# Attention of the second layer: one of four value products issued ahead of the first score tile

### What is the reference?

```python
B, N, D = x.shape                                    # 2, 1024, 256
h = film(rmsnorm(x, norm1_w), cond, film1_w, film1_b)
Q = h @ q_w + q_b
K = h @ k_w + k_b
V = h @ v_w + v_b
scores = jnp.einsum('bnd,bmd->bnm', Q, K) * D ** (-0.5)
attn = jax.nn.softmax(scores, axis=-1)
out = jnp.einsum('bnm,bmd->bnd', attn, V)
x = x_in + (out @ proj_w + proj_b)
```

### What was edited?

The list of jobs for the stage "att" begins with value product 0, then score tiles 0 and 1, then value products 1 to 3. All engines follow the new order, for both batch entries. The number and the size of the instructions stay, and so does the order of the jobs that use the banks of PA, since score tiles use none of them.

```diff
 def attention(stage):
 
     if stage == "att":
-        jobs = [("s", 0), ("s", 1)] + [("v", j) for j in range(TWO)]
+        jobs = [("v", 0), ("s", 0), ("s", 1)] + [("v", j) for j in range(1, TWO)]
         for t in range(NT - 1):
             jobs += [("t", t)] + [("s", t + 2)] * (t + 2 < NT) + [("o", t - 2)] * (t >= 2)
         return jobs
```

### Where does the old version spend its time?

One profiled execution on the slowest core, in us unless ns is written; L12 is line 12 of the kernel. 1 busy time (PEld: TensorE's weight loads), 2 busy tenths in 40 slices (PEclk: granted clock), 3 DMA queues, 4 the chain that ended last, 5 costly groups with the idle time before them and its releaser, 6 DMA issues.

```text
span 924.4 us, 13211 instructions
## 1 busy us (share of the span) xinstructions
PE 853.0 (92%) x4966; PEld 528.4 (57%) x4966; DVE 683.3 (74%) x1187; ACT 430.1 (47%) x760; POOL 225.7 (24%) x384
## 2 busy tenths in 40 slices
PE   3699799999999999999988979999999999999993
PEld 0267588995896799888763444333333343334342
DVE  6777677766653857763824888999999999999376
ACT  1020233214333235233322217888887888888760
POOL 1723112220200300310210360134323233333411
PEclk9779899999999999999997998999999999999997
DMA  9433300011000000000177730042342505000111
GB/s 325 177 99 131 102 38 2 1 46 50 1 1 1 1 1 1 1 1 1 69 159 189 205 135 1 18 84 55 59 71 37 88 21 88 20 26 25 26 46 45
DMA packets 27838, 56.60 MB, mean 61 GB/s; under 512 B 6970, under 2 KB 14636, under 8 KB 27518
## 3 DMA queue, kind: packets, MB, share of 16 engines
q1 hardware_dynamic: 21056, 43.62, 18.1%
q0 software_dynamic: 6720, 12.15, 4.5%
HBM read 38.48 MB, written 14.91 MB: 58 GB/s over the span
## 4 chain that ended last, share of the span: by engine, by line
PE 84%; DVE 7%; ACT 3%; DMA 3%; issue 2%; POOL 1%; SPq 0%; DVEq 0%; ACTq 0%
PE PA L1309 14%; PE PA L1320 14%; PE PA L1094 9%; PE PD L1116 9%; PE PA L1046 6%; PE PD L1291 6%; PE PA L1197 5%; PE PD L1167 5%; PE PA L1038 2%; PE PD L1376 2%; PE PD L960 2%; PE PD L1046 2%; PE PA L1178 1%; DVE ST L1504 1%; PE PA L1187 1%
## 5 line engine op out<-in xcount | busy, mean ns | idle before, releaser
L1821 DVE TENSOR_REDUCE NMX<-PD 128x2 f32<-128x1024 f32 x256 | 302.2, 1221 | 27.5 <-PE PD L1291 23.1
L943 ACT ACTIVATE R<-PA 128x512 f32<-128x512 f32 x512 | 266.9, 603 | 70.4 <-PE PA L1309 68.6
L1309 PE MATMUL PA<-STKR 50*128 50x512 f32 x512 | 184.8, 452 | 3.6 <-ACT R L943 2.5
L1309 PEld LDWEIGHTS PA<-STKR 50*128 50x128 f32 x512 | 82.8, 187 | 151.2 <-ACT R L943 140.6
L1291 PE MATMUL PD<-STKR 48*128 48x512 f32 x512 | 149.1, 454 | 8.1 <-DMA STKR<-qk_terms 4.2
L879 ACT ACTIVATE R<-PA,VEC 128x512 f32<-128x512 f32 x64 | 43.8, 688 | 112.8 <-PE PA L1094 93.5
L1116 PE MATMUL PD<-WHR,HSR 128*128 128x256 f32 x512 | 95.1, 285 | 0.4 <-DVE HSR L1694 0.4
L1094 PE MATMUL PA<-XSR,WHR 128*128 128x512 f32 x256 | 81.9, 402 | 6.9 <-issue 5.3
L1116 PEld LDWEIGHTS PD<-WHR,HSR 128*128 128x128 f32 x512 | 82.2, 191 | 5.6 <-issue 1.5
L1291 PEld LDWEIGHTS PD<-STKR 48*128 48x128 f32 x512 | 61.2, 187 | 34.0 <-issue 14.1
L1116 PE MATMUL PD<-WLR,HSR 128*128 128x256 f32 x256 | 72.4, 283 | 0.0
(11 more groups left out here) (262 smaller groups left out, 1180.2 us busy)
## 6 DMA issues: line engine op xcount, KB each, us to landing
STKR<-qk_terms SPq DMA_DIRECT2D x32, 384.0 KB, 8.7
R<-in_l_w SPq DMA_DIRECT2D x8, 1024.0 KB, 5.7
W<-in_w SPq DMA_DIRECT2D x4, 1024.0 KB, 9.8
qk_terms<-PARTS SPq DMA_DIRECT2D x8, 512.0 KB, 3.2
qk_terms<-PARTS POOLq DMA_DIRECT2D x8, 512.0 KB, 3.9
R<-in_wcond SPq DMA_DIRECT2D x1, 3584.0 KB, 11.5
S<-row_reciprocals POOLq DMA_DIRECT2D x56, 64.0 KB, 2.1
X<-in_x SPq DMA_DIRECT2D x4, 512.0 KB, 13.9
```

What stands on the lines that cost most here:

```text
L943: act.activation(PB[:, n % 2, j, :], PA[:, e % NEB, :], ACT.Exp).then_inc(s_exp3, 1)
L1309: pe.matmul(PA[:, e % NEB, :], KS[rows, slot(gg), jj, kt * P:(kt + 1) * P], QS[rows, slot(gg), jj, c * HALF:(c + 1) * HALF], start=True, s ...
L1821: ve.tensor_reduce(out, PD[:, o:o + NROW, :], axis=AX_X, op=ALU.max, negate=True).then_inc(s_mred, 1)
```

### How fast was the old version?

| what | value |
|---|---|
| median of 3 runs | 924.55 us (924.38 to 925.51) |
| profiled execution | 927.46 us, span 924.4 us, mean granted TensorE clock 0.966 |
| busy over the span | PE 853.0 us (92%), DVE 683.3 (74%), ACT 430.1 (47%), POOL 225.7 (24%) |
| chain that ended last | PE 84%, DVE 7%, ACT 3%, DMA 3% |
| first entry: first score tile to first transposes | 226.26 to 238.73 us |
| second entry: the same | 302.92 to 315.41 us |
| granted clock | 1.00 from 200 to 450 us, 0.92 from 450 to 600, 0.98 behind |

### Did it help?

About level: a run takes 0.30% less time than it did.

The changed kernel takes 922.39 us against 925.23 us for the kernel before (medians of 20 runs each): a ratio of 0.9970, 95% interval 0.9963 to 0.9978, that is 2.8 us or 0.3% faster, with 2.0 to 3.4 us inside the interval. The profiled execution has a span of 919.2 us at a mean granted clock of 0.968 (before: 924.4 us, 0.966); TensorE's busy time is 851.0 us (before: 853.0 us).

A forecast was written before the change was run, and what follows sets the result against it. TensorE was taken to bound the kernel in both attention passes; 1.73 us (first entry) plus 0.5 us (second) made 2.2 us off 924.55 us, predicting 922.3 us, range 921.6 to 923.3.

The forecast's parts named there:

- The product fits into the wait whole: TensorE's waits of 1.66 and 1.56 us before the first score tile take the 1.73 us product nearly whole; tile start unchanged.
- First entry: 1.73 us are kept: First batch entry's attention: the first exponential is done at 231.9 us, long before the transposes, so all 1.73 us are kept.
- Second entry: about 0.5 us are kept: Second entry's first transposes: second half waits for the second product's bank, starting near 315.4 instead of 315.9 us.
- The rest of the program passes the gain on: Behind the attention the chain is TensorE work nearly throughout, so the 2.2 us gain passes on.
- The sum: Both entries' attention together: 1.73 + 0.5 = 2.2 us off 924.55 us.
- The clock: Between 450 and 600 us, grant averaging 0.92: another microsecond of reduced TensorE clock, counted only in the slower case.
- the case of a slower kernel: Product misses the wait, gaining nothing, and shifted work meets another microsecond of reduced clock: 925.6 us, chance 0.03.

### Why was the prediction right?

The forecast was a gain of 2.2 us, to 922.3 us; measured were 2.8 us (2.0 to 3.4), 922.39 us. That the time agrees to 0.1 us is in part luck: the forecast started from 924.55 us, a median of 3 runs, and over 20 runs the kernel before takes 925.23 us, 0.7 us more, while the gain came out 0.6 us larger. What the forecast found is the gain, to 0.6 us.

The main cause of the gain: one value product (the matmuls that make two of the eight row tiles of V), 1.73 us of TensorE work that needs nothing of K, fills the 1.66 and 1.56 us, one wait in each of the two batch entries, in which TensorE waited before its first score tile for VectorE to extract the last low half of K from PSUM. Moved to a place where it fills no wait (between the two score tiles) the same product gained nothing: 925.25 against 925.78 us, ratio 0.9996 (0.9986 to 1.0005).

- **The product fits into the wait whole.** It does. The first score tile starts 0.80 us behind the start of the last extraction of K, where it started at 0.90 us (first entry) and 0.80 us (second). The bank was free, and the extraction of K kept its pace.
- **First entry: 1.73 us are kept.** 1.80 us, from 14.17 to 12.37 us between the start of the last extraction of K and the third score tile. The 0.07 us more lie in the first score tile's start (0.90 to 0.80 us); why it was later by 0.10 us is open, as the second entry's tile started at 0.80 us behind an idle stretch too. With the edit in the first entry alone this stretch was 12.35 us.
- **Second entry: about 0.5 us are kept.** 0.62 us, from 14.08 to 13.46 us in the same stretch. The prediction had read that VectorE arrives late, behind the normalisation, and that the second half of the first transposes would then wait for the bank of product 1, whose extraction ends at the same time in either order. The trace after has that wait, 0.75 us, in front of that half, and the extraction ends at 312.34 us (311.65 + 0.69), 13.00 us behind the start of the last extraction of K; before it was 315.10 - 302.12 = 12.98 us. The half starts 0.05 us behind that end (312.39 us), where the forecast had it 0.3 us behind, and so 0.62 rather than 0.5 us are kept. With the normalisation moved out of VectorE's way the stretch fell from 13.46 to 12.35 us and the wait was gone, so this step is shown, not only argued.
- **The rest of the program passes the gain on.** From the third score tile of the second entry to the next MLP's first turn of its input the lead goes from 3.40 to 3.34 us (356.15 against 352.81 us). To the first score product of the last layer it is 3.49 us (483.15 against 479.66 us), by then through the whole second MLP.
- **The sum.** 2.42 us are found in the two stretches, against 2.2 us forecast. The measured 2.8 us is 0.4 us more than 2.42, within its interval.
- **The clock.** The sum put a change of TensorE's granted clock at nothing, and the case of a slower kernel had the shifted work meet one more microsecond of reduced clock between 450 and 600 us. The traces show the opposite sign, as the next paragraph tells.

What of this is not settled is that last difference. A part of it can lie where TensorE's clock is reduced. Windows over 470 to 510 us (columns: window, its us, busy us and count of PE, PEld, DVE, ACT and POOL, granted clock, DMA share, GB/s), before and then after:

```profile
470.00:510.00 40.00, 31.79 (x171) 18.48 (x171) 16.55 (x36) 7.64 (x14) 6.53 (x8) 0.83 0.75 170
```

```profile
470.00:510.00 40.00, 31.67 (x168) 18.45 (x168) 21.16 (x47) 7.65 (x14) 6.67 (x8) 0.87 0.88 188
```

The granted clock is 0.83 there before and 0.87 after, a mixture of stretches at 2.4 GHz and at 1.2 GHz. It falls in or right behind an idle stretch of TensorE of 4.19 us (before) and 4.05 us (after), which waits for the stacked Q and K to arrive (before: 1.00 until 480 us, 0.50 from 483 to 489 us; after: 1.00 until 480 us, 0.67 from 480 to 483 us), and the lead of the profiled execution grows from 3.49 us at 480 us to 4.88 us at 497 us (501.65 against 496.77 us for the same matmul). Of the 20 runs of the changed kernel 10 had a mean clock of 0.968 or 0.969 and spans of 918.6 to 920.4 us, and the other 10 had 0.967 or less and 920.5 to 922.1 us. The kernels in which no wait is filled never reached 0.968: 21 later runs of the kernel before and the 10 runs with the product between the score tiles all had 0.967 or less. Beside them, 3 of 6 runs with the edit in the first entry alone and 8 of 10 with two products ahead of the scores had 0.969 or 0.970; this last kernel gained 3.9 us (2.3 to 4.9) where its stretches gained 2.37 us. (With the normalisation moved all 4 runs had 0.964 or less, but that kernel has a stretch of reduced clock of its own, from 356 to 362 us.) So the better clock goes with the filled waits and is not the chance of single runs alone. The Trainium skill, page "TensorE: Matmul & The Clock Gate", section "Part 1: The HAM clock gate", says that the clock gate's observation runs freely and does not start with the kernel, so that the point of a change of clock shifts from run to run; the two groups of runs agree with a dependence of that kind. By what way a filled wait makes the better group more frequent, and whether any earlier arrival at this stretch would do it, is not shown. A kernel with the same 2.4 us gained elsewhere would tell.

### What carries over to other kernels?

A wait of TensorE for an extraction is worth filling with work that needs only old inputs and a free bank, and the worth at that place is the filled idle time and no more: the same product one place later gained nothing, a second product beside the first gained nothing further in the stretches. Then look at the engine that extracts the moved work, because a wait can be handed on: where VectorE was free the full 1.8 us were kept, where it came late from a normalisation only 0.6 us, as the extraction of the next bank ended when it always had. Emptying its queue by moving the normalisation back did free these 1.1 us, but made the kernel 0.5% slower than it was before any change (930.69 against 925.78 us), as TensorE then waited 6.0 us (4.2 + 1.8) for the normalisation and what was queued behind it, and ran at a granted clock of 0.50 from 356 to 362 us.

### What I had not expected of the hardware

Two groups of runs of one kernel on one core, 919.6 and 921.4 us of span on average, go with a mean granted clock of 0.969 and 0.967. A change of 2.4 us is no larger than 1.4 times this distance, so single profiled executions mislead here: by their spans the change would be worth 5.2 us (924.4 - 919.2), of which 0.98 us lie ahead of the changed code, 2.42 us in the attention and 1.4 us (4.88 - 3.49) in the stretch with the reduced clock; the last 0.4 us lie elsewhere. The stretches from the last extraction of K to the third score tile, at a granted clock of 1.00, agreed to 0.02 us between kernels that have the same code in them: 12.37, 12.35 and 12.35 us with one product ahead in the first entry, and 14.08, 14.08 and 14.09 us in the second entry with the wait for K unfilled.
